# Halves of h turned by transposing DMAs for fourteen of sixteen token tiles

## The chip, the cores and the metric

One core of a Trainium2 chip runs the kernel. The metric is the device time of one execution in microseconds (us); lower is better. The kernel before takes 572.68 us (median of three runs, 572.61 to 573.01).

## The reference

One transformer layer over 2 x 1024 tokens of width 256, in float32 on the outside. The part that matters here is the second half, for every token:

```
x1  = layernorm(x + attention(x))             # 16 heads of 16
gu  = x1 @ ternary(w_gate_up).T               # 256 -> 2048
h   = silu(gu[:1024]) * gu[1024:]
hn  = h * rsqrt(mean(h*h) + eps)
z   = x1 + hn @ ternary(w_proj).T             # 1024 -> 256
out = layernorm(z)
```

The product with `w_proj` needs h with its 1024 columns on the partitions, so every token tile of h (128 tokens by 1024 columns) has to be turned.

## The kernel before, in words

The program is raw: five engines, each with its own list of instructions in a fixed order, and semaphores between them. An engine starts an instruction only when all earlier ones of its own list have been issued and the semaphores that it waits for have been reached.

The first 446 us are projections, attention and the ternary rounding of the weights; the change touches nothing there. Then comes the token loop, `tiles(engine, one)`: sixteen token tiles (`NT = 16`) of 128 tokens, and `one(t, u, r)` called for t = 0 to 18 on PE, ScalarE, VectorE and GpSimd, with four stages of different tiles in flight in each call. With t the tile whose gate and up products are made, the lists of one call are, in order:

- **PE** (`one`, L588): `gate_up(t)`, 16 matmuls (L581); the transposes of h of tile t-2 into PSUM, 8 for the high half and 8 for the low half (L598); `turn_x1(t+1)`, 4 transposes (L562); `project_out(t+2)`, 4 matmuls (L569); the down product of tile t-2, 16 matmuls (L610). The down product waits for the copy of x1 of tile t+1 out of PSUM (L605), because both use bank 7.
- **ScalarE** (L727): silu of tile t (L739); the high half hh of tile t-1, h times its inverse root mean square rounded to float16 (L743); the two copies of turned h of tile t-2 out of PSUM (L734); the squares of h of tile t with their sum (L751).
- **VectorE** (L886): z of tile t-3 (L894), x1 of tile t+1 and its two float16 parts (L898, L906, L913) with the statistics of z in between; h of tile t, here called hid (L920); the copy of turned x1 of tile t+1 (L884); the low half hl of tile t-1, what hh leaves (L929, it reads hh); the output zo of tile t-3 (L934); y of tile t+2 and its statistics (L938, L940, L943); the scaled attention output of tile t+3 (L878).
- **GpSimd** (L1069): for tile t-3 the inverse deviation of z (L1073, L1075); for tile t+2 that of y, rs1 (L1078, L1080), which waits for the statistics of L943; for tile t the inverse root mean square, inv (L1083, L1086), which waits for the sum of L751.
- **SP** (L448): one store of zo per tile (L450).

h is kept as two float16 halves (`hhl`, two buffers), and turned h as `hT` (two buffers), because the product is made of both halves in turn: `for a in range(2)` in L607 to L611. `late(t)` is true for the last calls (t of 15 and over), where VectorE makes the copy of the turned low half instead of ScalarE.

Two places of the lists matter in what follows. The high half waits only for `inv`, and the low half for the high half:

```
act.wait_ge(inv_done, t)
ge(act, hT_ready, 2 * (t - 2))
act.activation(hhl[nu][:, 0], hid[nu], ACT.Copy, scale=inv[:, nu:nu + 1]).then_inc(hh_done, 1)
```

Of the kernel before, what the change touches and what calls it, by code (L numbers as in the profile page):

```python
# [27 lines left out]
ALU = mybir.AluOpType  # L28
ACT = mybir.ActivationFunctionType
# [38 lines left out]
WARM = 2  # L68
EARLY_V = 6
HALF = ST // 2  # L70
MROWS = 3
LOOP_STEPS = 12
assert LOOP_STEPS == NTCH and LOOP_STEPS % BUFS == 0
# [2 lines left out]
def layer(nc, x, x_t, w_qk, b_qk, w_v, b_v, w_o, b_o, w_gu, w_p, tables, eye, scratch, rden_scratch, out):  # L76
    with ExitStack() as ctx:
# [3 lines left out]
        def sem(name):  # L81
            return ctx.enter_context(nc.semaphore(name))

        def ge(eng, s, value):

            if not isinstance(value, int) or value > 0:
                eng.wait_ge(s, value)
# [145 lines left out]
        ssq_done, veh_done, inv_done = sem("ssq_done"), sem("veh_done"), sem("inv_done")  # L233
        hh_done, hl_done, hT_ready = sem("hh_done"), sem("hl_done"), sem("hT_ready")
        hT_sb = [sem("hT_high_sb"), sem("hT_low_sb")]
        down, z_done, stats2 = sem("down"), sem("z_done"), sem("stats2")
        ve2_done, rs2_done, zo_done = sem("ve2_done"), sem("rs2_done"), sem("zo_done")
        out_stored = [sem(f"out_stored{u}") for u in range(2)]
# [69 lines left out]
        def exists(i, limit=PAIRS):  # L308

            return not isinstance(i, int) or 0 <= i < limit  # L310
# [8 lines left out]
        def late(t):  # L319

            return isinstance(t, int) and t >= NT - 1
# [8 lines left out]
        def _(sp):  # L330
# [114 lines left out]
            steps(sp, step)  # L445
            spread_reciprocals(B * KT - 1, B * KT)

            for t in range(NT):  # L448
                sp.wait_ge(zo_done, t + 1)
                sp.dma_start(out[t * P:(t + 1) * P, :], zo[t % 2]).then_inc(out_stored[t % 2], 16)  # L450
            for u in range(2):
                sp.wait_ge(out_stored[u], 16 + 16 * (NT // 2))

# [2 lines left out]
        def _(pe):  # L456
# [131 lines left out]
            def one(t, u, r):  # L588
                begun = isinstance(t, int) and t == 0
                if exists(t, NT):  # L590
                    for c in range(F // CH if begun else 0, 2 * F // CH):
                        gate_up(t, u, c)
                if exists(t - 2, NT):
                    for a in range(2):
                        ge(pe, hT_sb[a], t - 2)
                        pe.wait_ge((hh_done, hl_done)[a], t - 1)
                        for f in range(FT):
                            tr = pe.transpose(hTp[a][:, f * P:(f + 1) * P], hhl[u][:, a, f * P:(f + 1) * P], eyeh[:])  # L598
                        tr.then_inc(hT_ready, 1)
                if exists(t + 1, NT) and not begun:  # L600
                    turn_x1(t + 1, 1 - u)
                if exists(t + 2, NT) and not begun:
                    project_out(t + 2, u)
                if exists(t - 2, NT):
                    pe.wait_ge(x1T_sb, t + 2 if exists(t + 1, NT) else NT)  # L605
                    ge(pe, z_done, t - 2)
                    for a in range(2):  # L607
                        pe.wait_ge(hT_sb[a], t - 1)
                        for f in range(FT):
                            mm = pe.matmul(dp, hT[u][:, a, f, :], wpT[:, f, :],  # L610
                                           start=(a == 0 and f == 0), stop=(a == 1 and f == FT - 1))  # L611
                    mm.then_inc(down, 1)
# [56 lines left out]
        def _(act):  # L669
# [57 lines left out]
            def one(t, u, r):  # L727
                nu = 1 - u

                def copy_hT(a):  # L730
                    if exists(t - 2, NT):
                        act.wait_ge(hT_ready, 2 * (t - 2) + (a + 1))
                        ge(act, down, t - 3)
                        act.activation(hT[u][:, a].rearrange("p f t -> p (f t)"), hTp[a], ACT.Copy).then_inc(hT_sb[a], 1)  # L734

                if exists(t, NT):
                    act.wait_ge(gate, t + 1)
                    ge(act, hid_done, t)
                    act.activation(silu, gu[:, 0:F], ACT.Silu).then_inc(silu_done, 1)  # L739
                if exists(t - 1, NT):  # L740
                    act.wait_ge(inv_done, t)
                    ge(act, hT_ready, 2 * (t - 2))
                    act.activation(hhl[nu][:, 0], hid[nu], ACT.Copy, scale=inv[:, nu:nu + 1]).then_inc(hh_done, 1)  # L743
                copy_hT(0)
                if not late(t):
                    copy_hT(1)
                if exists(t, NT):
                    act.wait_ge(hid_done, t + 1)
                    ge(act, ssq_done, t)
                    ge(act, inv_done, t - 1)  # L750
                    act.activation(junk, hid[u], ACT.Square, accum_out=ssq[:, u:u + 1]).then_inc(ssq_done, 1)  # L751
# [26 lines left out]
        def _(dve):  # L778
# [107 lines left out]
            def one(t, u, r):  # L886
                T, nu = t + 2, 1 - u
                begun = isinstance(t, int) and t == 0
                if isinstance(t, int) and t == -2:
                    normalize(0, 0)  # L890

                if exists(t - 3, NT):
                    dve.wait_ge(down, t - 2)
                    dve.tensor_tensor(z[nu], dp, row(resid, t - 3), ALU.add).then_inc(z_done, 1)  # L894
                if exists(t + 1, NT):
                    x1 = row(resid, t + 1)
                    dve.wait_ge(rs1_done, t + 2)
                    dve.tensor_scalar(x1, y[nu], mv1[:, nu, 0:1], rs1[:, nu:nu + 1], ALU.subtract, ALU.mult  # L898
                                      ).then_inc(x1_done, 1)
                if exists(t - 3, NT):  # L900
                    dve.wait_ge(z_done, t - 2)
                    dve.bn_stats(st2[:, nu], z[nu]).then_inc(stats2, 1)
                if exists(t + 1, NT):
                    dve.wait_ge(x1_done, t + 2)
                    ge(dve, x1T_ready, t)
                    dve.tensor_scalar(x1hl[nu][:, 0], x1, UP, None, ALU.mult).then_inc(x1h_done, 1)  # L906
                if exists(t - 3, NT):
                    dve.wait_ge(stats2, 2 * (t - 3) + 1)
                    dve.nop(nofuse=True)
                    dve.bn_aggr(mv2[:, nu], st2[:, nu]).then_inc(stats2, 1)  # L910
                if exists(t + 1, NT):
                    dve.wait_ge(x1h_done, t + 2)
                    dve.scalar_tensor_tensor(out=x1hl[nu][:, 1], in0=x1, scalar=UP, in1=x1hl[nu][:, 0],  # L913
                                             op0=ALU.mult, op1=ALU.subtract).then_inc(x1l_done, 1)
                if begun:
                    copy_x1T(t + 1, nu)
                if exists(t, NT):
                    dve.wait_ge(silu_done, t + 1)
                    dve.wait_ge(up, t + 1)
                    dve.tensor_tensor(hid[u], silu, gu[:, F:2 * F], ALU.mult).then_inc(hid_done, 1)  # L920
                if exists(t + 1, NT) and not begun:
                    copy_x1T(t + 1, nu)
                if late(t) and exists(t - 2, NT):
                    dve.wait_ge(hT_ready, 2 * (t - 2) + 2)
                    dve.wait_ge(down, t - 3)
                    dve.tensor_copy(hT[u][:, 1].rearrange("p f t -> p (f t)"), hTp[1]).then_inc(hT_sb[1], 1)
                if exists(t - 1, NT):
                    dve.wait_ge(hh_done, t)
                    dve.scalar_tensor_tensor(out=hhl[nu][:, 1], in0=hid[nu], scalar=inv[:, nu:nu + 1], in1=hhl[nu][:, 0],  # L929
                                             op0=ALU.mult, op1=ALU.subtract).then_inc(hl_done, 1)  # L930
                if exists(t - 3, NT):
                    dve.wait_ge(rs2_done, t - 2)
                    dve.wait_ge(out_stored[nu], 16 * r + 16)
                    dve.tensor_scalar(zo[nu], z[nu], mv2[:, nu, 0:1], rs2[:, nu:nu + 1], ALU.subtract, ALU.mult  # L934
                                      ).then_inc(zo_done, 1)
                if exists(T, NT):
                    dve.wait_ge(o_proj, T + 1)
                    dve.tensor_tensor(y[u], op, row(resid, T), ALU.add).then_inc(y_done, 1)  # L938
                    dve.wait_ge(y_done, T + 1)
                    dve.bn_stats(st1[:, u], y[u]).then_inc(stats1, 1)  # L940
                    dve.wait_ge(stats1, 2 * T + 1)
                    dve.nop(nofuse=True)
                    dve.bn_aggr(mv1[:, u], st1[:, u]).then_inc(stats1, 1)  # L943
                if exists(T + 1, NT):
                    normalize(T + 1, nu)
                if isinstance(t, int) and t == 0:
                    invert_sums(B * KT - 1)
# [211 lines left out]
```

## Time and profile before

| what | value |
|---|---|
| median of three runs | 572.68 us |
| the profiled execution, its own time | 573.86 us |
| its span (first to last instruction) | 572.1 us |
| PE busy over the span | 544.4 us, 95% |
| VectorE busy | 478.0 us, 84% |
| ScalarE busy | 416.2 us, 73% |
| GpSimd busy | 210.6 us, 37% |
| mean granted TensorE clock | 0.993 of 2.4 GHz |

Times in the rows are microseconds from the start of the span unless marked ns. PE is the TensorE's matmul side and PEld its weight loads, which run beside it; DVE is VectorE, ACT ScalarE, POOL GpSimd, SPq the DMA queue of SP. L598 is line 598 of the kernel. A timeline row gives start, duration, engine, line, operation, what it writes and reads, the count of merged instructions, and in brackets the idle time of its engine just before with what ended it. The profiled execution lies 1.18 us above the median.

### The profile page before, as it was taken

What the parts mean: (1) busy time and instruction counts of PE and PEld (TensorE: products, weight loads), DVE (VectorE), ACT (ScalarE), POOL (GpSimd) and SP (SyncE); (2) the same over time, 40 slices, a digit from 0 to 9 for tenths busy, and PEclk for the clock granted to TensorE, in tenths of its full rate; (3) what the DMA queues carried; (4) which work ended last, traced back from release to release, by engine and by line L of the source; (5) the groups of instructions that cost most, each with busy time, mean ns of one, the idle gap of its engine ahead of it and who ended that gap; (6) DMA issues with size and microseconds to landing.
All of it is one profiled execution on the core that took longest, in us unless ns stands there. A gap on an engine that the chain in (4) does not pass through costs nothing.

```text
span 572.1 us, 9445 instructions
## 1 busy us (share of the span) xinstructions
PE 544.4 (95%) x3156; PEld 219.8 (38%) x3156; DVE 478.0 (84%) x873; ACT 416.2 (73%) x726; POOL 210.6 (37%) x406
## 2 busy tenths in 40 slices
PE   8975999999999999999999999999999899999994
PEld 3343522333323333333333333333233366666654
DVE  3997999898998988989989889898834488888865
ACT  6444646878878788788787887887787666666672
POOL 0666601254343432533334425310621133333322
PEclk9997999999999999999999999999999999999999
DMA  8969604202302212023021130304100010000001
GB/s 279 354 156 239 158 16 152 63 7 61 66 6 61 44 28 62 7 61 65 9 60 40 31 63 6 62 8 99 33 7 11 13 32 21 19 20 20 20 18 38
DMA packets 25648, 36.00 MB, mean 63 GB/s; under 512 B 5504, under 2 KB 19200, under 8 KB 25600
## 3 DMA queue, kind: packets, MB, share of 16 engines
q1 hardware_dynamic: 25600, 35.41, 24.3%
q8 instruction: 25, 0.41, 0.3%
q14 instruction: 23, 0.19, 0.1%
HBM read 24.45 MB, written 8.52 MB: 58 GB/s over the span
## 4 chain that ended last, share of the span: by engine, by line
PE 84%; DVE 9%; issue 3%; ACT 2%; DMA 1%; POOL 1%; POOLq 0%; DVEq 0%; ACTq 0%; SPq 0%
PE psum L522 22%; PE psum L508 21%; PE psum L493 19%; PE psum L581 8%; PE psum L610 5%; PE psum L569 2%; PE psum L479 2%; PE psum L598 2%; DVE mx L825 2%; DVE resid L805 2%; DVE probs L805 1%; DMA stage<-nmT 1%; PE psum L469 1%; PE psum L460 1%; ACT probs L734 1%
## 5 line engine op out<-in xcount | busy, mean ns | idle before, releaser
L825 DVE TENSOR_REDUCE mx<-psum 128x1 f32<-128x512 f32 x512 | 320.3, 683 | 36.3 <-PE psum L493 34.4
L758 ACT ACTIVATE probs<-psum 128x512 f32<-128x512 f32 x512 | 273.8, 596 | 74.9 <-PE psum L508 73.5
L493 PE MATMUL psum<-stage 96*128 96x512 bf16 x512 | 192.1, 382 | 7.3 <-DVE mx L825 3.6
L508 PE MATMUL psum<-stage 99*128 99x512 bf16 x512 | 192.4, 382 | 1.8 <-ACT probs L758 1.6
L522 PE MATMUL psum<-probs,vst 128*32 128x512 f32 x1024 | 140.5, 605 | 0.0
L508 PEld LDWEIGHTS psum<-stage 99*128 99x128 bf16 x512 | 49.4, 97 | 149.8 <-ACT probs L758 94.3
L493 PEld LDWEIGHTS psum<-stage 96*128 96x128 bf16 x512 | 49.6, 98 | 70.8 <-DVE mx L825 38.8
L581 PE MATMUL psum<-wT,stage 128*128 128x512 bf16 x256 | 58.2, 379 | 1.4 <-ACT osb L718 0.8
L1046 POOL TENSOR_TENSOR tq<-tsign 128x512 bf16<-128x512 bf16 x12 | 13.9, 1156 | 73.3 <-ACT tsign L768 73.3
L522 PEld LDWEIGHTS psum<-probs,vst 128*32 128x32 f32 x1024 | 20.7, 108 | 45.4 <-ACT probs L758 33.8
L1078 POOL TENSOR_SCALAR ve<-mv 128x1 f32<-128x1 f32 x16 | 6.4, 401 | 85.1 <-DVE mv L943 85.1
L1009 POOL CAST negm<-nm 128x8 bf16<-128x8 f32 x32 | 6.1, 191 | 83.7 <-DVE nm L841 83.7
L739 ACT ACTIVATE stage<-psum 128x1024 f32<-128x1024 f32 x16 | 16.4, 1024 | 27.9 <-PE psum L581 27.9
L581 PEld LDWEIGHTS psum<-wT,stage 128*128 128x128 f16 x256 | 24.6, 98 | 31.1 <-issue 4.3
L610 PE MATMUL psum<-wT,probs 128*128 128x256 bf16 x256 | 30.6, 273 | 4.3 <-ACT probs L734 3.7
L920 DVE TENSOR_TENSOR stage<-stage,psum 128x1024 f32<-128x1024 f32 x16 | 19.5, 1221 | 16.3 <-PE psum L581 8.8
L469 PE MATMUL psum<-early,wqk 128*128 128x512 f32 x64 | 29.1, 609 | 3.3 <-DVE probs L805 2.6
L734 ACT ACTIVATE probs<-psum 128x1024 f16<-128x1024 f16 x29 | 28.2, 1020 | 3.8 <-PE psum L598 2.5
L610 PEld LDWEIGHTS psum<-wT,probs 128*128 128x128 f16 x256 | 24.6, 98 | 9.5 <-issue 3.6
L1027 POOL TENSOR_SCALAR gscale<-gsum 128x8 bf16<-128x8 f32 x12 | 2.8, 236 | 51.7 <-DVE gsum L834 51.7
L743 ACT ACTIVATE probs<-stage,inv 128x1024 f16<-128x1024 f32 x16 | 18.3, 1147 | 3.8 <-POOL inv L1086 3.8
L929 DVE SCALAR_TENSOR_TENSOR probs<-stage,inv,probs 128x1024 f16<-128x1024 f32 x16 | 20.4, 1276 | 0.0
(88 smaller groups left out, 561.3 us busy)
## 6 DMA issues: line engine op xcount, KB each, us to landing
stage<-qk_parts SPq DMA_DIRECT2D x32, 192.0 KB, 3.6
stage<-qk_parts SPq DMA_DIRECT2D x32, 128.0 KB, 4.0
qk_parts<-part SPq DMA_DIRECT2D x8, 384.0 KB, 5.0
qk_parts<-wT SPq DMA_DIRECT2D x8, 384.0 KB, 4.7
early<-x_t SPq DMA_DIRECT2D x4, 512.0 KB, 8.2
attn<-w_gu SPq DMA_DIRECT2D x1, 2048.0 KB, 14.1
stage<-qk_parts SPq DMA_DIRECT2D x32, 64.0 KB, 4.0
resid<-x SPq DMA_DIRECT2D x2, 1024.0 KB, 7.0
```

Of the source, the lines that this page charges most:

```text
L469: mm = pe.matmul(projected[2 * a + e], wqk[:, a, kt, e * P:(e + 1) * P], xT[:, c, kt, :], start=(kt == 0), stop=(kt == KT - 1))
L493: pe.matmul(scores[turn_of(m)], qst[0:KROWS, kk, h, t * P:(t + 1) * P], kst[0:KROWS, kk, h, half * CH:(half + 1) * CH], start=True, stop=T ...
L508: pe.matmul(scoresT[bank_of(i, m)], kst[0:KROWS + MROWS, kk, h, key * P:(key + 1) * P], qst[0:KROWS + MROWS, kk, h, c * CH:(c + 1) * CH], ...
L522: mm = pe.matmul(pv[32 * g:32 * g + 32, :], vst[:, (k + d) % 2, key, h, :], probs[:, (4 * s + g) % 8, :], start=(key == 0), stop=(key == S ...
L581: mm = pe.matmul(gu[:, c * CH:(c + 1) * CH], x1T[u][:, a, kt, :], wguT[:, kt, c * CH:(c + 1) * CH], start=(a == 0 and kt == 0), stop=(a == ...
L610: mm = pe.matmul(dp, hT[u][:, a, f, :], wpT[:, f, :], start=(a == 0 and f == 0), stop=(a == 1 and f == FT - 1))
L734: act.activation(hT[u][:, a].rearrange("p f t -> p (f t)"), hTp[a], ACT.Copy).then_inc(hT_sb[a], 1)
L743: act.activation(hhl[nu][:, 0], hid[nu], ACT.Copy, scale=inv[:, nu:nu + 1]).then_inc(hh_done, 1)
L758: act.activation(probs[:, m % 8, :], scoresT[bank_of(i, m)], ACT.Exp, scale=SCALE).then_inc(exp_done, 1)
L825: dve.tensor_reduce(mx[:, h, c // 2, c % 2:c % 2 + 1], scores[turn_of(m)], AX_X, ALU.max).then_inc(sc_used, 1)
L920: dve.tensor_tensor(hid[u], silu, gu[:, F:2 * F], ALU.mult).then_inc(hid_done, 1)
L929: dve.scalar_tensor_tensor(out=hhl[nu][:, 1], in0=hid[nu], scalar=inv[:, nu:nu + 1], in1=hhl[nu][:, 0], op0=ALU.mult, op1=ALU.subtract).th ...
```

## The change

The first fourteen token tiles (`BY_DMA = NT - 2`) lose the sixteen transposes on PE and the two copies out of PSUM on ScalarE. In their place SP issues two transposing DMAs per tile, from `hhl` straight to `hT`, one for each half: the high one when hh is done, the low one when hl is done, both after the down product that last read this buffer of `hT`. The down product of these tiles waits for the landing of the DMAs, and hh and hl wait for the landing of the DMA that read the same buffer of `hhl` two tiles earlier. The last two tiles (14 and 15) keep the transposes on PE; for them ScalarE copies the high half and VectorE the low half. In the list of ScalarE, hh of tile t-1 now stands ahead of silu of tile t; in the list of VectorE, hl of tile t-1 now stands ahead of hid of tile t. In the list of SP the transposes of tile t+2 stand ahead of the store of tile t.

```diff
@@ -68,6 +68,7 @@
 WARM = 2
 EARLY_V = 6
 HALF = ST // 2
+BY_DMA = NT - 2
 MROWS = 3
 LOOP_STEPS = 12
 assert LOOP_STEPS == NTCH and LOOP_STEPS % BUFS == 0
@@ -233,6 +234,7 @@
         ssq_done, veh_done, inv_done = sem("ssq_done"), sem("veh_done"), sem("inv_done")
         hh_done, hl_done, hT_ready = sem("hh_done"), sem("hl_done"), sem("hT_ready")
         hT_sb = [sem("hT_high_sb"), sem("hT_low_sb")]
+        hT_landed = [[sem(f"hT_{name}_landed{u}") for u in range(2)] for name in ("high", "low")]
         down, z_done, stats2 = sem("down"), sem("z_done"), sem("stats2")
         ve2_done, rs2_done, zo_done = sem("ve2_done"), sem("rs2_done"), sem("zo_done")
         out_stored = [sem(f"out_stored{u}") for u in range(2)]
@@ -445,9 +447,19 @@
             steps(sp, step)
             spread_reciprocals(B * KT - 1, B * KT)
 
-            for t in range(NT):
-                sp.wait_ge(zo_done, t + 1)
-                sp.dma_start(out[t * P:(t + 1) * P, :], zo[t % 2]).then_inc(out_stored[t % 2], 16)
+            def turn_h(t, a):
+
+                sp.wait_ge((hh_done, hl_done)[a], t + 1)
+                ge(sp, down, t - 1)
+                sp.dma_start_transpose(hT[t % 2][:, a], hhl[t % 2][:, a]).then_inc(hT_landed[a][t % 2], 16)
+
+            for t in range(-2, NT):
+                if t + 2 < BY_DMA:
+                    for a in range(2):
+                        turn_h(t + 2, a)
+                if t >= 0:
+                    sp.wait_ge(zo_done, t + 1)
+                    sp.dma_start(out[t * P:(t + 1) * P, :], zo[t % 2]).then_inc(out_stored[t % 2], 16)
             for u in range(2):
                 sp.wait_ge(out_stored[u], 16 + 16 * (NT // 2))
 
@@ -590,9 +602,9 @@
                 if exists(t, NT):
                     for c in range(F // CH if begun else 0, 2 * F // CH):
                         gate_up(t, u, c)
-                if exists(t - 2, NT):
+                if exists(t - 2, NT) and t - 2 >= BY_DMA:
                     for a in range(2):
-                        ge(pe, hT_sb[a], t - 2)
+                        ge(pe, hT_sb[a], t - 2 - BY_DMA)
                         pe.wait_ge((hh_done, hl_done)[a], t - 1)
                         for f in range(FT):
                             tr = pe.transpose(hTp[a][:, f * P:(f + 1) * P], hhl[u][:, a, f * P:(f + 1) * P], eyeh[:])
@@ -605,7 +617,10 @@
                     pe.wait_ge(x1T_sb, t + 2 if exists(t + 1, NT) else NT)
                     ge(pe, z_done, t - 2)
                     for a in range(2):
-                        pe.wait_ge(hT_sb[a], t - 1)
+                        if t - 2 < BY_DMA:
+                            pe.wait_ge(hT_landed[a][u], 16 * ((t - 2) // 2 + 1))
+                        else:
+                            pe.wait_ge(hT_sb[a], t - 1 - BY_DMA)
                         for f in range(FT):
                             mm = pe.matmul(dp, hT[u][:, a, f, :], wpT[:, f, :],
                                            start=(a == 0 and f == 0), stop=(a == 1 and f == FT - 1))
@@ -728,19 +743,20 @@
                 nu = 1 - u
 
                 def copy_hT(a):
-                    if exists(t - 2, NT):
-                        act.wait_ge(hT_ready, 2 * (t - 2) + (a + 1))
+                    if exists(t - 2, NT) and t - 2 >= BY_DMA:
+                        act.wait_ge(hT_ready, 2 * (t - 2 - BY_DMA) + (a + 1))
                         ge(act, down, t - 3)
                         act.activation(hT[u][:, a].rearrange("p f t -> p (f t)"), hTp[a], ACT.Copy).then_inc(hT_sb[a], 1)
 
+                if exists(t - 1, NT):
+                    act.wait_ge(inv_done, t)
+                    if t - 3 >= 0:
+                        act.wait_ge(hT_landed[0][nu], 16 * ((t - 3) // 2 + 1))
+                    act.activation(hhl[nu][:, 0], hid[nu], ACT.Copy, scale=inv[:, nu:nu + 1]).then_inc(hh_done, 1)
                 if exists(t, NT):
                     act.wait_ge(gate, t + 1)
                     ge(act, hid_done, t)
                     act.activation(silu, gu[:, 0:F], ACT.Silu).then_inc(silu_done, 1)
-                if exists(t - 1, NT):
-                    act.wait_ge(inv_done, t)
-                    ge(act, hT_ready, 2 * (t - 2))
-                    act.activation(hhl[nu][:, 0], hid[nu], ACT.Copy, scale=inv[:, nu:nu + 1]).then_inc(hh_done, 1)
                 copy_hT(0)
                 if not late(t):
                     copy_hT(1)
@@ -914,20 +930,22 @@
                                              op0=ALU.mult, op1=ALU.subtract).then_inc(x1l_done, 1)
                 if begun:
                     copy_x1T(t + 1, nu)
+                if exists(t - 1, NT):
+                    dve.wait_ge(hh_done, t)
+                    if t - 3 >= 0:
+                        dve.wait_ge(hT_landed[1][nu], 16 * ((t - 3) // 2 + 1))
+                    dve.scalar_tensor_tensor(out=hhl[nu][:, 1], in0=hid[nu], scalar=inv[:, nu:nu + 1], in1=hhl[nu][:, 0],
+                                             op0=ALU.mult, op1=ALU.subtract).then_inc(hl_done, 1)
                 if exists(t, NT):
                     dve.wait_ge(silu_done, t + 1)
                     dve.wait_ge(up, t + 1)
                     dve.tensor_tensor(hid[u], silu, gu[:, F:2 * F], ALU.mult).then_inc(hid_done, 1)
                 if exists(t + 1, NT) and not begun:
                     copy_x1T(t + 1, nu)
-                if late(t) and exists(t - 2, NT):
-                    dve.wait_ge(hT_ready, 2 * (t - 2) + 2)
+                if exists(t - 2, NT) and t - 2 >= BY_DMA:
+                    dve.wait_ge(hT_ready, 2 * (t - 2 - BY_DMA) + 2)
                     dve.wait_ge(down, t - 3)
                     dve.tensor_copy(hT[u][:, 1].rearrange("p f t -> p (f t)"), hTp[1]).then_inc(hT_sb[1], 1)
-                if exists(t - 1, NT):
-                    dve.wait_ge(hh_done, t)
-                    dve.scalar_tensor_tensor(out=hhl[nu][:, 1], in0=hid[nu], scalar=inv[:, nu:nu + 1], in1=hhl[nu][:, 0],
-                                             op0=ALU.mult, op1=ALU.subtract).then_inc(hl_done, 1)
                 if exists(t - 3, NT):
                     dve.wait_ge(rs2_done, t - 2)
                     dve.wait_ge(out_stored[nu], 16 * r + 16)
```

## Rows read from the trace of the kernel before

**Rows 1.** Windows: busy us (instructions) by engine, granted clock, DMA share, GB/s

```profile
471.00:543.00 72.00, 72.00 (x560) 49.41 (x558) 61.42 (x141) 50.22 (x61) 27.58 (x60) 1.00 0.06 20
...
557.00:564.00 7.00, 5.01 (x57) 4.53 (x58) 5.57 (x11) 3.29 (x5) 1.92 (x4) 1.00 0.12 40
```

**Rows 2.** Chain of waits, one steady tile: start us, us, what

```profile
512.42 0.89 PE psum L598 x16
513.31 0.22 PE psum L562 x4
513.53 0.92 PE psum L569 x4
514.45 1.75 PE psum L610 x16
516.20 3.45 PE psum L581 x16
```

**Rows 3.** Timeline, one steady tile: start, us, engine, line, operation [idle before, releaser]

```profile
512.53 1.22 DVE L920 TENSOR_TENSOR stage<-stage,psum 128x1024 f32<-128x1024 f32 x1 [0.48 <-PE psum L581]
512.90 1.94 ACT L734 ACTIVATE probs<-psum 128x1024 f16<-128x1024 f16 x2
...
513.66 0.42 DVE L884 COPY stage<-psum 128x512 f16<-128x512 f16 x1
514.00 1.27 DVE L929 SCALAR_TENSOR_TENSOR probs<-stage,inv,probs 128x1024 f16<-128x1024 f32 x1
...
514.29 1.91 PE L610 MATMUL psum<-wT,probs 128*128 128x256 bf16 x16
...
515.19 0.41 DVE L934 TENSOR_SCALAR stage<-stage,mv,rs 128x256 f32<-128x256 f32 x1
515.51 0.42 DVE L938 TENSOR_TENSOR stage<-psum,resid 128x256 f32<-128x256 f32 x1
...
515.97 0.43 DVE L940 BATCH_NORM_STATS2 st<-stage 128x6 f32<-128x256 f32 x1
...
516.50 0.18 DVE L943 BATCH_NORM_AGGREGATE mv<-st 128x2 f32<-128x6 f32 x1
...
516.77 0.43 POOL L1078 TENSOR_SCALAR ve<-mv 128x1 f32<-128x1 f32 x1 [4.00 <-DVE mv L943]
...
517.28 0.56 POOL L1080 TENSOR_TENSOR rs<-ve,neghalf 128x1 f32<-128x1 f32 x1
...
517.93 0.19 POOL L1083 TENSOR_SCALAR veh<-ssq 128x1 f32<-128x1 f32 x1
517.96 1.03 ACT L739 ACTIVATE stage<-psum 128x1024 f32<-128x1024 f32 x1 [2.09 <-PE psum L581]
518.21 0.65 POOL L1086 TENSOR_TENSOR inv<-veh,neghalf 128x1 f32<-128x1 f32 x1
...
518.89 1.15 ACT L743 ACTIVATE probs<-stage,inv 128x1024 f16<-128x1024 f32 x1
```

**Rows 4.** Timeline, the first tiles: hh of tile 0, hid of tiles 1, 2 and 3

```profile
455.30 1.15 ACT L743 ACTIVATE probs<-stage,inv 128x1024 f16<-128x1024 f32 x1 [1.10 <-POOL inv L1086]
455.51 1.21 DVE L920 TENSOR_TENSOR stage<-stage,psum 128x1024 f32<-128x1024 f32 x1
...
461.65 1.21 DVE L920 TENSOR_TENSOR stage<-stage,psum 128x1024 f32<-128x1024 f32 x1
...
469.11 1.22 DVE L920 TENSOR_TENSOR stage<-stage,psum 128x1024 f32<-128x1024 f32 x1 [1.03 <-PE psum L581]
```

**Rows 5.** Timeline, the last tiles: hid of tiles 14 and 15

```profile
548.71 1.22 DVE L920 TENSOR_TENSOR stage<-stage,psum 128x1024 f32<-128x1024 f32 x1 [0.69 <-PE psum L581]
...
555.80 1.22 DVE L920 TENSOR_TENSOR stage<-stage,psum 128x1024 f32<-128x1024 f32 x1 [2.35 <-PE psum L581]
```

**Rows 6.** DMA queue totals: packets, MB, share of 16 engines; issues: count, KB, us to landing

```profile
q1 hardware_dynamic: 25600, 35.41, 24.3%
...
wqk<-w_qk SPq DMA_DIRECT2D x2, 256.0 KB, 5.5
```


## The prediction

> **What bounds the kernel now.** I read the page's engine shares first (PE 95%), then the busy times by window, because the change lives in the token loop alone. In a stretch of 72 us of that loop PE is busy all 72 us, VectorE 61.4 and ScalarE 50.2 [rows 1]. So PE looks like the bound, and the chain of waits says the same: one steady tile is PE from end to end, 0.89 (transposes of h) + 0.22 + 0.92 + 1.75 + 3.45 = 7.23 us [rows 2]. From hid of tile 3 at 469.11 to hid of tile 14 at 548.71 are 79.60 us, 7.236 us a tile over 11 tiles [rows 4, 5]. Read so, the change would save 0.89 us on each tile.
>
> The timeline is the third view, and it says something else: other rings of waits are close behind PE. VectorE is short of a full tile by less than 1.5 us (61.4 of 72), and its order decides what waits for what [rows 3]. I therefore looked for every chain that leads from one tile to the same place of the next.
>
> **The change, part by part.**
>
> *Removed.* On PE 16 transposes a tile, 0.89 us [rows 2]; PE then needs 7.23 - 0.89 = 6.34 us a tile. On ScalarE two copies, 1.94 us [rows 3], which end no wait of the steady chain [rows 2]: worth nothing by themselves.
>
> *The ring behind PE.* Down of tile t-2 waits for the copy of turned x1 (L884); that copy stands behind hid (L920), which waits for the last gate and up matmul, and these follow the down product on PE. From start to start: L920 to L884 1.13, the copy 0.42, down 1.91, gate and up 3.45, and 512.53 - 512.42 = 0.11 to the next hid, with 0.04 for the handover from copy to PE as I estimate it from the 0.03 between L1086 and L743: 7.06 us [rows 2, 3]. So even with nothing else in the way only 7.24 - 7.06 = 0.18 us a tile can be had, not 0.89.
>
> *Moved: hl ahead of hid on VectorE, hh ahead of silu on ScalarE.* This closes a new ring. Before, hl of tile t-1 stood behind hid and the copy of x1, where hh had long been done. Now hid of tile t is queued on VectorE behind hl of tile t-1, which waits for hh, which waits for inv from GpSimd; and GpSimd makes inv of tile t-1 only behind rs1 of tile t+1, which needs the statistics of y that VectorE makes after hid of tile t-1. One turn of the ring, start to start, with every term from the steady tile [rows 3]:
>
> - hl to hid: 1.19 (514.00 to 515.19, the time that L929 holds VectorE)
> - hid to the copy of x1: 1.13 (512.53 to 513.66)
> - that copy to the next instruction, now zo: 0.34 (513.66 to 514.00)
> - zo to y 0.32, y to its statistics 0.46, statistics to L943 0.53
> - L943 to ve on GpSimd 0.27, ve to rs1 0.51, rs1 to the inv pair 0.65 + 0.28
> - inv to hh 0.68, hh to hl 1.15 + 0.03 (handover as from L1086 to L743) = 1.18
>
> Sum 7.54 us. Silu, also behind hh, takes 1.03 [rows 3] against hl's 1.19, so it is beside hl and not on the ring. Does hl really wait? In the profile VectorE is through with x1's halves 0.48 us before hid at 512.53, at 512.05 [rows 3]; hh of that period ends at 518.89 + 1.15 - 7.24 = 512.80. hl would find its input 0.75 us late, and all behind it on VectorE (hid, the copy that frees PE, zo, y) is late with it. PE, with 6.34 us of work, then idles 1.2 us a tile. The price is 7.54 - 7.236 = 0.30 us a tile, instead of a saving.
>
> *The start.* Hid of tile 1 ran at 455.51, beside hh of tile 0 (455.30, 1.15 us) [rows 4]. Now it comes after hh and hl: 455.30 + 1.15 + 0.03 + 1.19 = 457.67, 2.16 late. The next two turns have no output instruction yet (0.32 less): 457.67 + 2 x 7.22 = 472.11 for hid of tile 3, against 469.11 [rows 4]: 3.00 late. Eleven turns of 7.54 lead to hid of tile 14 at 555.05, against 548.71 [rows 5]: 6.34 late.
>
> *The end.* From hid of tile 14 to that of 15 the statistics of y are gone, and the ring behind PE rules: 7.06, against 7.09 before [rows 5]. Behind that, tiles 14 and 15 are turned on PE in both kernels, with the copies in the same order behind hh of tile 15: nothing.
>
> *Added: 28 transposing DMAs of 256 KB on SP.* In the list of SP nothing stands in their way: the store queued ahead belongs to an earlier zo, and the wait for down of two tiles before is over when hh is done. The high half, issued when hh ends, is needed when the down product of that tile starts: 0.03 + 1.19 + 1.13 + 0.42 = 2.77 us until PE is let go, and one turn of 7.54 later, so 10.3 us. The low half is issued 1.30 us later and is needed 0.9 us later, so 9.9. The wait of hh and hl for the landing two tiles back has still more room. No transposing DMA is in the trace. The nearest row is a plain load of the same 256 KB, 5.5 us to landing [rows 6]; I take that, and it is hidden. What it may take at most without a cost is 9.9 us to landing and half a turn, 3.77 us, of throughput. From below the bound is nothing, since the sum doesn't change. From above: all packets of the trace took 0.243 x 16 x 572.1 / 25600 = 87 ns each on their DMA engine [rows 6]; if turning moves one destination row of 128 tokens (256 bytes) at that price, a half is 1024 rows, 1024 x 87 ns / 16 = 5.6 us. That end is a rival below. The landing wait adds nothing on PE's queue that down did not wait for already.
>
> **The sum.** 573.86 us, the profiled execution's own time, + 6.3 = 580.2. That execution lies 1.18 above the median, so the forecast is 579.0 us.
>
> **The rivals.**
>
> *DMA-bound.* If a half takes 5.6 us of throughput, a tile takes 11.2, and down waits for landings, then hh and hl for their buffers. From tile 3 to 14: 11 x (11.2 - 7.24) = 43.6, with the 3 us of the start 620.5, or 619 on the median. It decides from 3.77 us a half; each us beyond costs 22. For it: nothing in the trace shows the speed. Against it: the DMA engines are 6% busy in the loop [rows 1], and a plain transfer of the size lands in 5.5 us. The Trainium skill, "VectorE: DVE Perf Modes", section "The three transpose paths", has 1309 ns for one 128x128 turn by DMA; eight of them one behind the other would be an estimated 10.5 us a half, and the time some 727 us. Its page "DMA: Bandwidth & Descriptors", section "Latency and other measured facts", gives a transposing DMA 261 GB/s, by which a half would be an estimated 1.0 us and this rival would have no case. No row here shows either.
>
> *Faster (the other side).* hl does not hold up hid, because hh comes in time; then the ring behind PE rules, 11 x (7.236 - 7.06) = 1.9 us less, 572.0, or 570.8 on the median. For it: PE is busy all 72 us [rows 1]. It decides from the point where inv comes 0.75 us earlier relative to x1. Against it: GpSimd's order, which the diff leaves alone.
>
> *Clock.* PE will idle 1.2 us a tile. The granted clock stays 1.00 where PE is busy 5.01 of 7 us [rows 1], so I give this no chance of its own.
>
> **How the numbers follow.** My forecast has 0.76; its own range is 577 to 582 (0.1 us of error a turn is 1.1 us, the same again for the start). DMA-bound has 0.15, spread from 582 far beyond 619; faster 0.06; a ring that binds only in part, near no change, 0.03. The range 573 to 592 takes the forecast, most of the near case and the mildest quarter of DMA-bound, and leaves out about 0.18. A measurement of this kernel tells 0.2% (1.1 us) from no change. Faster 0.06, same 0.03, slower 0.91.
>
> **What would show it.** In the profile after: hid (L920's successor) every 7.54 us from tile 3 to 14, and 2.2 us late already at tile 1; VectorE idle some 0.75 us before hl, ended by hh of ScalarE; PE idle about 1.2 us before the down product, ended by the copy of x1 and not by a DMA. Wrong would be: PE's down product released by the landing of a transposing DMA (landing over 9.9 us), a period under 7.24, or an undelayed hid of tile 1.

## The result and the profile after

The changed kernel takes 580.50 us (median of four, 580.39 to 581.42) against 572.85 of the kernel before in the same comparison: ratio 1.0128, 95% interval 1.0114 to 1.0143. It is slower by 7.65 us; forecast was 579.0, slower, inside 573 to 592. The profiled execution took 581.42 us with a span of 579.6; it is the slowest of the four.

The steady stretch of the token loop first, as in [rows 1] (busy us and instructions of PE, PEld, VectorE, ScalarE, GpSimd; granted clock, DMA share, GB/s):

```profile
460.00:467.00 7.00, 6.96 (x23) 2.90 (x24) 4.22 (x9) 2.89 (x4) 1.73 (x4) 0.59 0.80 137
...
473.00:548.00 75.00, 64.59 (x394) 39.88 (x400) 62.31 (x140) 31.63 (x41) 27.44 (x60) 1.00 0.47 88
```

PE, full before, is now idle 10.4 of 75 us; VectorE is as busy as it was; the DMA share went from 0.06 to 0.47. Who waits for whom in that stretch says where the idle time comes from (engine, line, waited for: us in total, times, longest):

```profile
ACT probs L755 <- POOL inv L1104: 27.6, 10, 2.8
...
PE psum L625 <- DVE stage L900: 10.0, 10, 1.0
DVE probs L937 <- ACT probs L755: 7.9, 10, 0.8
```

Together they are the forecast ring: hh (L755) waits for inv (L1104), hl (L937) waits 0.79 us a tile for hh, and PE's down product (L625) waits 1.0 us a tile for the copy of turned x1 (L900). No row has a wait for a transposing DMA. The timeline of one steady tile, against [rows 3]:

```profile
514.62 0.43 POOL L1096 TENSOR_SCALAR ve<-mv 128x1 f32<-128x1 f32 x1 [4.32 <-DVE mv L961]
...
515.13 0.56 POOL L1098 TENSOR_TENSOR rs<-ve,neghalf 128x1 f32<-128x1 f32 x1
...
516.05 0.65 POOL L1104 TENSOR_TENSOR inv<-veh,neghalf 128x1 f32<-128x1 f32 x1
...
516.74 1.15 ACT L755 ACTIVATE probs<-stage,inv 128x1024 f16<-128x1024 f32 x1 [2.76 <-POOL inv L1104]
...
517.92 1.28 DVE L937 SCALAR_TENSOR_TENSOR probs<-stage,inv,probs 128x1024 f16<-128x1024 f32 x1 [0.79 <-ACT probs L755]
...
519.13 1.22 DVE L942 TENSOR_TENSOR stage<-stage,psum 128x1024 f32<-128x1024 f32 x1
520.26 0.42 DVE L900 COPY stage<-psum 128x512 f16<-128x512 f16 x1
...
520.73 1.92 PE L625 MATMUL psum<-wT,probs 128*128 128x256 bf16 x16 [1.03 <-DVE stage L900]
...
522.16 0.43 POOL L1096 TENSOR_SCALAR ve<-mv 128x1 f32<-128x1 f32 x1 [4.32 <-DVE mv L961]
```

One turn is read from the first row to the last: 522.16 - 514.62 = 7.54 us, the forecast figure, and inside it hl directly follows hh, hid directly follows hl, and the copy directly follows hid.

The chain of waits, one period, has no PE in it at all any more, where [rows 2] was PE alone:

```profile
515.78 0.20 POOL veh L1101
516.05 0.66 POOL inv L1104
516.74 1.16 ACT probs L755
517.92 0.70 DVE probs L937
...
519.13 1.22 DVE stage L942
520.34 0.33 DVE stage L900
520.67 0.32 DVE stage L952
520.99 0.34 DVE stage L956
521.36 0.44 DVE st L958
521.89 0.19 DVE mv L961
522.16 0.44 POOL ve L1096
```

The start shows the second loss, at tile 2, where the forecast had none (timeline of PE and VectorE, against [rows 4]):

```profile
458.44 1.22 DVE L942 TENSOR_TENSOR stage<-stage,psum 128x1024 f32<-128x1024 f32 x1
...
460.04 6.40 PE L593 MATMUL psum<-wT,stage 128*128 128x512 bf16 x16 [2.32 <-DVE stage L900]
...
466.55 1.22 DVE L942 TENSOR_TENSOR stage<-stage,psum 128x1024 f32<-128x1024 f32 x1 [0.93 <-PE psum L593]
```

PE had idled 2.32 us for the late copy and then made the sixteen gate and up matmuls of tile 2 in 6.40 us, against 3.62 us for sixteen at full clock: the granted clock averages 0.59 over 460 to 467 us, and it is the lower of the two levels, 1.2 GHz, for most of it. Hid of tile 2 then waits 0.93 us for PE.

The transposing DMAs over the whole run: what an issue takes on SP (ns, minimum, median and maximum), and the time from issue to landing:

```profile
L454 SPq DMA_TRANSPOSE probs<-probs x28: 1232/1277/3521, 457.2 to 557.5; - x28
...
DMA to landing us min/median/max: 3.1/3.2/7.8
```

### The profile page after: what moved, and what is told of

The parts are those of the page before. It is cut to its first block, busy times and chain, and to the rows that moved or that the text cites. A ratio compares the mean times of both kernels' runs of the same rounds, so it can differ in the third digit from the quotient of the medians.

```text
span 579.6 us, 8972 instructions
## 1 busy us (share of the span) xinstructions
PE 536.8 (93%) x2921; PEld 207.4 (36%) x2932; DVE 478.7 (83%) x872; ACT 391.3 (68%) x699; POOL 210.7 (36%) x406
## 4 chain that ended last, share of the span: by engine, by line
PE 69%; DVE 16%; issue 5%; POOL 4%; ACT 4%; DMA 1%; DVEq 0%; POOLq 0%; ACTq 0%; SPq 0%
PE psum L534 22%; PE psum L520 21%; PE psum L505 19%; DVE stage L942 3%; ACT probs L755 3%; PE psum L491 2%; PE psum L593 2%; DVE mx L841 2%; DVE resid L821 2%; POOL inv L1104 2%; DVE probs L937 2%; DVE probs L821 1%; POOL rs L1098 1%; DMA stage<-nmT 1%; PE psum L625 1%
## 5 line engine op out<-in xcount | busy, mean ns | idle before, releaser
L593 PE MATMUL psum<-wT,stage 128*128 128x512 bf16 x245 | 59.4, 393 | 4.2 <-DVE stage L900 2.3
L625 PE MATMUL psum<-wT,probs 128*128 128x256 bf16 x256 | 30.8, 273 | 17.2 <-DVE stage L900 13.4
L755 ACT ACTIVATE probs<-stage,inv 128x1024 f16<-128x1024 f32 x16 | 18.4, 1149 | 38.9 <-POOL inv L1104 38.9
L767 ACT ACTIVATE stage<-stage 128x1024 bf16<-128x1024 f32 x16 | 16.9, 1057 | 26.4 <-DVE stage L942 26.4
L625 PEld LDWEIGHTS psum<-wT,probs 128*128 128x128 f16 x256 | 23.8, 98 | 25.3 <-DVE stage L900 18.3
L937 DVE SCALAR_TENSOR_TENSOR probs<-stage,inv,probs 128x1024 f16<-128x1024 f32 x16 | 20.6, 1285 | 13.0 <-ACT probs L755 13.0
L733 ACT ACTIVATE osb<-psum 64x512 f32<-64x512 f32 x32 | 18.8, 588 | 1.6 <-PE psum L534 1.2
```

The lines of the kernel that those rows point to most:

```text
L593: mm = pe.matmul(gu[:, c * CH:(c + 1) * CH], x1T[u][:, a, kt, :], wguT[:, kt, c * CH:(c + 1) * CH], start=(a == 0 and kt == 0), stop=(a == ...
L625: mm = pe.matmul(dp, hT[u][:, a, f, :], wpT[:, f, :], start=(a == 0 and f == 0), stop=(a == 1 and f == FT - 1))
L733: act.activation(osb[64 * h:64 * h + 64, :], pv[64 * h:64 * h + 64, :], ACT.Copy).then_inc(o_ready, 1)
```

## The experiments

All times are in us, marks are taken from start to start. All kernels share the first 446 us, yet hid of tile 0 starts anywhere from 449.3 to 451.6 us in their profiles. I therefore read each profile from hid of tile 0 on; zo of tile 15 is the last computation. Medians are compared by the ratio to the kernel before in the same comparison, as that kernel's own median moved between 572.9 and 574.3.

| kernel | hid 0 to 1 | steady period | hid 0 to 15 | hid 15 to zo 15 | loop | ratio (95%) |
|---|---|---|---|---|---|---|
| before | 4.62 | 7.24 | 104.91 | 13.64 | 118.55 | 1 |
| changed | 6.80 | 7.55 | 112.09 | 13.26 | 125.35 | 1.0128 (1.0114 to 1.0143) |
| old orders, DMAs kept | 4.62 | 7.09 | 103.73 | 14.95 | 118.68 | 0.9996 (0.9983 to 1.0010) |
| new orders alone, no DMA | 6.79 | 7.54 | 112.48 | 13.29 | 125.77 | 1.0117 (1.0091 to 1.0143) |
| inv first on GpSimd | 6.72 | 7.09 | 106.87 | 14.86 | 121.73 | 1.0065 (1.0042 to 1.0089) |
| filler at the start | 6.80 | 7.54 | 111.02 | 14.87 | 125.89 | 1.0120 (1.0101 to 1.0139) |
| both fillers | 6.79 | 7.55 | 111.07 | 13.27 | 124.34 | 1.0118 (1.0098 to 1.0138) |
| old orders, filler in the tail | 4.63 | 7.09 | 103.44 | 13.32 | 116.76 | 0.9988 (0.9969 to 1.0007) |
| hl ahead, hh not | 6.80 | 10.27 | 144.01 | 14.82 | 158.83 | 613.72 us, one run |
| turned twice | 6.79 | 7.55 | 112.15 | 13.27 | 125.42 | 580.95 us, one run |
| own bank | 4.62 | 6.72 | 99.40 | 12.36 | 111.76 | 0.9871 (0.9848 to 0.9893) |
| own bank, hl last | 4.62 | 6.57 | 97.71 | 13.78 | 111.49 | 0.9878 (0.9858 to 0.9898) |
| own bank, sums later | 4.63 | 6.72 | 96.99 | 13.80 | 110.79 | 0.9867 (0.9846 to 0.9889) |

My theory: the moved hl closes a ring through GpSimd and the DMAs are hidden. Rivals: the DMAs cost; PE is the bound and the order is innocent.

**The old orders, DMAs kept.**

```diff
 # ScalarE
+silu of tile t
 hh of tile t-1
-silu of tile t
 # VectorE
-hl of tile t-1
 hid of tile t
 copy of turned x1 of tile t+1
+hl of tile t-1
```

> The changed kernel with the orders of before on ScalarE (silu of tile t ahead of hh of tile t-1) and VectorE (hl of tile t-1 behind the copy of turned x1); the transposing DMAs stay. Theory (the moved hl closes a ring through GpSimd's inv; the DMAs themselves are hidden): the period falls from 7.55 to the ring behind PE, 7.06 us, hid of tile 1 is back 4.6 us after hid of tile 0 and TensorE's clock stays up there, so some 570 us, about 2.5 us under the kernel before. Rival (the DMAs are the cost, by landing or by contention): it stays at 580. Rival (PE is the bound and its 0.89 us a tile comes back in full): 562.

The period is 7.09 us and tile 1 is back at 4.62, so the order made the loss of the steady turns and of tile 1, and the DMAs did not. PE has less work, and yet only 0.15 us a tile comes back: the ring behind PE. Its chain ("issue" is time in which the engine waited for nothing that the profile shows):

```profile
513.00 0.43 DVE stage L900
513.47 1.92 PE psum L625 x16
515.39 3.47 PE psum L593 x16
...
518.95 0.06 DVE stage L936
519.01 0.11 issue
...
520.09 0.42 DVE stage L900
```

One landing does show. PE waits for a turned half of tile 0, and the step from hid of tile 2 to 3 is 7.88 us against 7.46 before:

```profile
463.84 1.91 PE L625 MATMUL psum<-wT,probs 128*128 128x256 bf16 x16 [0.96 <-DMA probs<-probs]
```

The whole was a miss: ratio 0.9996 instead of 570 us. By hid of tile 15 the loop is 1.18 us ahead of before, and the tail gives 1.31 back. There the down product of tile 14 stands behind 2.56 us of idle PE and runs at the lower clock:

```profile
560.07 3.55 PE L625 MATMUL psum<-wT,probs 128*128 128x256 bf16 x16 [2.56 <-ACT probs L749]
...
565.27 1.91 PE L625 MATMUL psum<-wT,probs 128*128 128x256 bf16 x16 [0.76 <-ACT probs L749]
```

**The new orders alone, on the kernel before.** TensorE transposes, ScalarE copies, no transposing DMA; only hh and hl moved ahead.

```diff
 # ScalarE
+hh of tile t-1
 silu of tile t
-hh of tile t-1
 # VectorE
+hl of tile t-1
 hid of tile t
 copy of turned x1 of tile t+1
-hl of tile t-1
```

> The kernel before, transposes on PE and copies on ScalarE and no transposing DMA, with only the two moves: hh ahead of silu on ScalarE, hl ahead of hid on VectorE. Theory: the same ring of 7.54 us, so 579 to 581 us, as slow as the changed kernel though no DMA is in it; hid of tile 1 some 6.8 us after hid of tile 0. Rival (the DMAs are the cost): 572 to 573, as before.

The whole slowdown without a single transposing DMA: period 7.54, tile 1 at 6.79, ratio 1.0117. With the run above this settles that the order, and not the way of turning, costs.

**Inv first on GpSimd.**

```diff
 # GpSimd, tile t
+veh, inv of tile t
 ve, rs1 of tile t+2
-veh, inv of tile t
```

> The changed kernel with GpSimd's pair for inv of tile t (veh, inv) ahead of its pair for rs1 of tile t+2, nothing else moved. Theory (the ring runs through GpSimd's order): inv no longer waits for the statistics of y, hh is in time for hl, and the ring behind PE rules: period 7.06 to 7.15; the late start of tile 1 (2.2 us) stays. 574 to 576 us. Rival (hl ahead of hid costs by itself, by VectorE's order, or the DMAs cost): 579 to 581.

With hl still ahead of hid the period falls to 7.09. So the ring runs through GpSimd's order, where the forecast had put it: in the steady turns hl ahead of hid costs nothing if inv is made ahead of rs1. The start stays late, 6.72. The ratio, 1.0065, is a little above what I expected (575 us to the 572.85 of the first comparison would be 1.004): the gate and up products of tile 2 take 6.24 us, behind 1.31 us of idle PE and 1.94 us shortly before (granted clock 0.58 over 460 to 466 us), and the tail is 1.2 us longer than before.

**A filler at the start; then one in the tail too; then the tail one with the old orders.**

```diff
 # PE, tile 1, behind project_out(3)
+10 x matmul(bank 4, wguT[:, 0, 0:128], wguT[:, 0, 0:512])
 # PE, behind the transposes of tile 14 (second and third kernel, 13 and 11 times)
+13 x matmul(bank 5, wguT[:, 0, 0:128], wguT[:, 0, 0:512])
```

> The changed kernel with ten matmuls of 512 columns into an unused bank on PE, ahead of the gate and up products of tile 2, where PE idles 2.3 us; their result is used by nobody. Theory (the 1.0 us that the start lost beyond the forecast is TensorE's clock, which falls after the idle time): these 16 gate and up matmuls take 3.5 instead of 6.4 us and the whole 0.9 to 1.1 us less, 579.5 us. Rival (the records of the slow matmuls are an effect of waiting, not of the clock): no change or slower.

> The changed kernel with the ten filler matmuls ahead of the gate and up products of tile 2, as in the run with the filler, and thirteen more behind the transposes of tile 14. Theory (all that the change lost beyond the ring is clock): clock 1.00 in both places, token loop 124.2 to 124.5 us against 125.35 of the changed kernel, ratio to the kernel before about 1.011. Rival: with the fillers PE is late for the down product, 125.4 or more.

> The run with the old orders and, behind the transposes of tile 14 on PE, eleven matmuls of 512 columns into an unused bank, whose result is used by nobody, where PE idled 2.6 us and then made the down product of tile 14 in 3.55 us at half the clock. Theory (the gain of the old orders was there, 1.2 us by hid of tile 15, and the clock in the tail took it back): that down product takes 1.9 us, the token loop 117.0 instead of 118.7 us, ratio to the kernel before about 0.997. Rival (the old orders with DMAs gain nothing): ratio 0.999 to 1.001.

With the filler PE's matmuls of tile 2 run at full speed:

```profile
456.85 2.32 PE L618 MATMUL psum<-wT 128*128 128x512 bf16 x10
459.33 3.63 PE L593 MATMUL psum<-wT,stage 128*128 128x512 bf16 x16 [0.16 <-DVE stage L903]
```

Hid of tile 15 is 1.07 us earlier than in the changed kernel, as expected. The whole is not: the tail is 1.61 us longer, for now the clock falls there, and the ratio 1.0120 is the changed kernel's within its interval. With both fillers the clock is 1.00 in both places and the loop 124.34 us, inside the 124.2 to 124.5 expected; with the old orders and a filler in the tail it is 116.76 (117.0 expected). In the profiles both loops come out as expected to 0.3 us. In the timed ratios neither gain shows: 1.0118 against 1.0128, and 0.9988 with an interval that holds both 1 and the 0.997 expected. The medians are too coarse for one microsecond, as the clock differs from one execution to the next: with the old orders and the filler, six of ten executions have a mean granted clock of 0.994 and take 570.7 to 572.0 us, the other four have 0.987 to 0.993 and take 572.6 to 576.4.

**Hl ahead, hh not.**

```diff
 # ScalarE only
+silu of tile t
 hh of tile t-1
-silu of tile t
```

> The changed kernel with silu of tile t again ahead of hh of tile t-1 on ScalarE; hl stays ahead of hid on VectorE. Theory (the ring): hh is late for another reason only if silu is in its way; silu waits for the gate product, which PE makes after the copy of turned x1, behind hid, so silu and hh stand in the ring one behind the other: period 8.5 us, some 592 us. Rival (no ring, the loss is spread over the engines): within 1 us of the changed kernel.

The steps from hid of tile 2 to 3 and from 3 to 4 are 8.59 us, so silu stands in the ring as expected. Ahead of tile 2 PE idles for the same 2.32 us as in the changed kernel, and here the clock stays up:

```profile
458.88 3.63 PE L593 MATMUL psum<-wT,stage 128*128 128x512 bf16 x16 [2.32 <-DVE stage L900]
```

From tile 4 on each step is 10.27: PE idles over 2 us a tile, the clock goes up and down within a tile, and the products, which are in this ring, get longer (2.44 for a down product of 1.92, 4.84 instead of 3.62 for gate and up):

```profile
505.91 4.84 PE L593 MATMUL psum<-wT,stage 128*128 128x512 bf16 x16
...
511.16 1.28 DVE L937 SCALAR_TENSOR_TENSOR probs<-stage,inv,probs 128x1024 f16<-128x1024 f32 x1 [3.27 <-ACT probs L759]
...
513.96 2.44 PE L625 MATMUL psum<-wT,probs 128*128 128x256 bf16 x16 [2.07 <-DVE stage L900]
```

That is 1.2 + 0.5 = 1.7 us, the difference of 10.27 and 8.59. I had expected 592 us and got 613.7: ring right, clock missed.

**Every half turned twice.**

```diff
-dma_start_transpose(hT[t % 2][:, a], hhl[t % 2][:, a])
+for turned in (spare, hT[t % 2][:, a]):
+    dma_start_transpose(turned, hhl[t % 2][:, a])
```

> The changed kernel with every half turned twice, once into a buffer that nobody reads and once into its place; hh, hl and the down product wait for both. Theory (the DMAs are hidden): four issues of 1.28 us are 5.1 us of a 7.55 us tile and landing is far below 9.9 us: 580 to 581.5 us, unchanged. Rival (the transposing DMAs, their queue or their traffic hold the tile up): 590 or more.

580.95 us, period 7.55, loop 125.42 against 125.35, though the DMA share of a steady 75 us rises from 0.47 to 0.83: doubling the DMAs costs nothing. In this kernel they are hidden, with room.

**Own bank for the down product; then hl last; then the load of the sums later.**

```diff
 BY_DMA = NT
 # PE: the down product in bank 4; no wait for the copy of turned x1
-pe.wait_ge(x1T_sb, ...)
 # PE, turn_x1: no wait for z
-ge(pe, z_done, t - 3)
 # second kernel, VectorE: hl of tile t-1 behind the statistics of y of tile t+2
 # third kernel, SP, hl in its old place:
-spread_reciprocals(last) ahead of the turnings of tile 0
+spread_reciprocals(last) behind the turnings of tile 0
```

> The orders of before as in the run with the old orders, all sixteen tiles turned by DMA, and the down product in bank 4 instead of bank 7, so that it waits no longer for the copy of turned x1 and the transposes of x1 wait no longer for z. Theory (the ring behind PE is that wait): it opens, and VectorE with its wait for rs1 is next, period 6.6 to 6.8 us: 564 to 567 us. Rival (PE's own rate or the DMAs bound the tile): no faster than the run with the old orders.

> As the run with its own bank for the down product, and hl moved to the end of VectorE's list of a tile, behind the statistics of y, so that VectorE makes hl while GpSimd makes rs1. Theory (VectorE's remaining idle time is that wait): period 6.4 us, PE and VectorE both full, 560 to 563 us. Rival (landing, now with hl 2 us later, binds): no faster than the run without this move.

> The run with its own bank for the down product, and the last load of the reciprocal row sums (512 KB, needed from tile 6 on) issued by SP behind the two turnings of tile 0 instead of ahead of them. Theory (the first turning lands late, 7 us, because it shares the DMA engines with this load): it lands in about 3.2 us, the step from hid of tile 2 to that of tile 3 falls from 9.2 to about 7 us, the whole 2 us less, ratio to the kernel before about 0.983. Rival (the first transposing DMA is slow by itself): no change, or slower where the load comes late.

All three stand on the old orders. Own bank: the ring behind PE opens, the period is 6.72 (6.6 to 6.8 expected), and the kernel is 1.3% faster than before. Here PE's 0.89 us a tile at last comes back in part. Not all of the gain is the bank's: `BY_DMA = NT` turns the last two tiles by DMA too, the step from hid of tile 14 to 15 is 5.63 (7.09 before) and the tail 12.36 (13.64). Nor are the DMAs hidden at the ends of this loop: PE waits 2.1 us for landings at tile 0 and 4.4 us in the tail. VectorE's remaining wait is for rs1, 0.42 us. I tried to hide it behind hl. The mean period fell to 6.57, not 6.4, and the whole is no faster. Steps of 6.37 and 6.77 alternate; in the longer ones hid waits 0.32 us for PE, and why they alternate the runs don't settle. That rs1 was not hidden shows in GpSimd's row:

```profile
505.48 1.28 DVE L966 SCALAR_TENSOR_TENSOR probs<-stage,inv,probs 128x1024 f16<-128x1024 f32 x1
505.72 1.46 POOL L1102 TENSOR_TENSOR rs<-ve,neghalf 128x1 f32<-128x1 f32 x1
```

The power that makes rs1 takes 0.56 us alone [rows 3]; issued while VectorE works on hl, it takes 1.46 in short and long steps alike, and ends 0.42 us after hl does. (In the run with inv first the power for z meets hl in the same way and takes 1.45 us, without being late for anything.) The engine that was to be hidden behind hl was held up by hl.

The third kernel answers a detail: in the changed kernel the first turnings take 7.2 to 7.8 us to land, not 3.2. With the 512 KB load of the row sums moved behind them they land in 3.2 and 3.1 us, and the step from hid of tile 2 to tile 3 falls from 9.17 to 6.76. The next two then take 6.7 and 5.8 us, beside that load: so it is the load beside them, not their being first. Loop and ratio (0.9867) improve by less than the 2 us expected, since the clock falls in the tail here. This is the lowest loop of all kernels tried; its ratio can't be told from that of the plain own bank. Both beat the kernel before and the changed one.

## Why the prediction was right, point by point

- *The ring* (7.54 forecast): 7.55 measured from tile 3 to 13, with VectorE's wait for hh 0.79 (0.75 forecast) and PE's wait, ended by the copy of x1, 1.03 (1.2 forecast; the down product takes 1.92 us from rest where I had it at 1.75 in the stream).
- *The start* (hid of tile 1 2.16 us late): 6.80 - 4.62 = 2.18.
- *The ring behind PE* (7.06): 7.09 in the three kernels in which it rules (old orders without and with the filler, inv first). In the chain of the old orders the copy to the down product, the down product, and hid to the copy are each 0.01 us longer than forecast.
- *The clock, given no chance*: this step failed. Steady, 1.0 us of idle time a tile did leave the clock at 1.00, as the row of before suggested. But PE had 2.3 us of idle time at the start, which followed from my own late tile 1 and which the forecast didn't price. Hid of tile 2 came at 14.91 us behind that of tile 0, where the forecast has 14.00. The fillers show the price as 1.0 us. The gap alone doesn't make the fall, though: with hl ahead and hh not, the same 2.32 us left the clock up, and with inv first it fell behind 1.31 us (with 1.94 shortly before). Nor does it seem to come in every execution: of the four of the new orders alone, one has a mean granted clock of 0.993 and takes 578.4 us, the other three 0.987 to 0.990 and 580.2 to 581.3. What decides stays open. The Trainium skill, "TensorE: Matmul & The Clock Gate", section "Why this matters for your kernels", advises against long idle gaps of PE between bursts of matmuls, as the clock then falls back to its lower level. This trace shows such a fall (6.40 us for 3.62 us of matmuls); the length of the gap does not sort the runs here.
- *The turns up to tile 14*: hid of tile 14 is 7.18 us late against 6.34, the clock's 1.0 less 0.2, since the last turn is 7.33 (GpSimd's first step for rs1 takes 0.22 us there and not 0.43; VectorE has no scaled attention output left to make beside it).
- *The end* (nothing): 13.26 against 13.64, 0.38 us gained. It is the moved hl again and not the turning, as the new orders alone have 13.29. Before, GpSimd's first step for inv of tile 15 fell beside hl of tile 14; now hl is done by then, and inv and hh of tile 15 come 0.4 us earlier (the kernel before, then the changed one):

```profile
557.54 1.28 DVE L929 SCALAR_TENSOR_TENSOR probs<-stage,inv,probs 128x1024 f16<-128x1024 f32 x1
558.32 0.55 POOL L1083 TENSOR_SCALAR veh<-ssq 128x1 f32<-128x1 f32 x1 [3.92 <-ACT stage L751]
```

```profile
566.22 0.19 POOL L1101 TENSOR_SCALAR veh<-ssq 128x1 f32<-128x1 f32 x1 [2.90 <-ACT stage L767]
```

- *The DMAs* (hidden; 5.5 us to landing taken): hidden, with 3.2 us. The DMA engines' busy share rose by 0.41 of 75 us for twenty halves, about 1.5 us a half of all sixteen. The 5.6 us at which the rival was priced was 3.6 times too much. Its count of packets was near, its price of one was not: 29568 packets came in for 28 halves, 1056 each (1024 assumed), and each took (0.322 x 579.6 - 0.243 x 572.1) x 16 / 29568 = 26 ns of a DMA engine [rows 6] and not 87.

```profile
q1 hardware_dynamic: 55168, 42.75, 32.2%
```

The 10.5 us that the prediction estimated from the Trainium skill, "VectorE: DVE Perf Modes", section "The three transpose paths" (eight turns one behind the other), is excluded by a landing of 3.2 us; the 1.0 us a half estimated from "DMA: Bandwidth & Descriptors" of the Trainium skill, section "Latency and other measured facts", is the nearer.

- *The sum* (+6.3): the loop of the profile has +6.80. It is that near in part by luck: the unforeseen fall of the clock and the unforeseen gain at the end pull against each other. The timed medians have +7.65, and the interval of the ratio is 6.5 to 8.2 us and holds 6.80, so the 0.85 between the two is not clear of the noise. In the two profiles hid of tile 0 starts 0.75 us apart (450.89 and 451.64), ahead of the change, where the kernels are alike.

## What to carry to other kernels

An engine that is full in the profile need not be the bound: write down each chain that leads from one tile to the same place of the next, through every engine's own order, and compare their sums; the longest after the change is the first estimate of the new period. A move that brings work forward on one engine is paid for by everything queued behind its wait, so ask first when the input of the moved instruction is made, and behind what on its own engine. When PE gets gaps, look at the clock at every single one, above all at the start and the end of a stage, and judge a gain of a microsecond by the stage's marks in the trace, not by medians. A trace is one execution, though, and the clock can fall in one and not in the next.

## What the runs showed of the hardware

- A transposing DMA of 128 x 1024 float16 between two places of SBUF holds SP's issue for 1.23 us at least and 1.28 in the median, and lands in 3.1 and 3.2 us (4.1 at most in the steady stretch of the changed kernel); beside a 512 KB load it lands in 5.8 to 8.2 us.
- The same 3.02 us of idle PE ahead of the down product of tile 14 left the clock at 1.00 in the changed kernel (1.97 us) and at the lower level with the filler at the start (3.57 us over sixteen matmuls). The same 2.32 us ahead of tile 2 took it down in the changed kernel (6.40 us over sixteen matmuls) and not with hl ahead and hh not (3.63 us). So the length of one gap alone doesn't tell. What else decides was not tried; in the changed kernel the start had been slow, and all that followed lay about 1 us later.
- GpSimd's power of a 128 x 1 column takes 0.56 us, and 1.46 where VectorE works on hl (two SBUF inputs) at the same time; its multiply-add of such a column (veh) takes 0.19 us, and 0.55 beside hl. The Trainium skill, "SBUF — State Buffer", section "SBUF: two separate sides", says that GpSimd and such a VectorE instruction share a pair of ports that the first of them holds for its whole length; these rows agree.
